# Small inputs in one load, a semaphore for the identity, half of the third weight matrix staged elsewhere, and a new order of work

### What does this kernel compute?

```python
x = x + tanh(g_xattn) * wkv(time_decay, time_first, layernorm(x), ctx)      # x: (8, 256, 512)
x = x + tanh(g_ffn)   * ffn(layernorm(x), w_gate, w_up, w_down, subln_weight)

def wkv(time_decay, time_first, k, v):       # a decayed scan over the 256 tokens, per channel
    # y_t = (sum_s<t of decayed e^k_s v_s + e^(u + k_t) v_t) / (the same without v)

def ffn(x, ...):                             # I = 2048
    gate, up = bit_linear(x, w_gate), bit_linear(x, w_up)
    activated = subln(up * relu(gate) ** 2, subln_weight)
    return bit_linear(activated, w_down)

def bit_linear(x, w):
    # x is rounded to 8 bits by the maximum of its row;
    # w is rounded to -1, 0, 1 times the mean of |w| over the whole matrix
```

### Which lines change?

Small inputs are joined: the decays, the first-token terms and the two gates, broadcast on the host, form one array of 128 x 10, which is loaded by the queue of ScalarE. The load of x for batch 0 is now the first of SyncE's queue. The identity has a semaphore of its own, for which TensorE waits; its 16-bit copy is made by GpSimd later, ahead of the first use. Two of the four chunks of the third matrix are staged in the memory that later holds the quantised activations and their transposition; the loads of these two wait for nothing, and the first quantised writes wait until the chunks have been read out. The order of loads, and that of the work of all five engines in the opening and in the loop, are changed. No piece of the work on the weights passes to another engine.

```diff
-        q16 = sb("q16", [P, 2, I], F16)
-        q_t = sb("q_t", [P, 2, IT, P], F16)
+        stage_q = sb("stage_q", [P, 2 * KT * CH])
+        q16 = stage_q[:, 0:KT * CH].bitcast(F16).rearrange("p (s i) -> p s i", s=2)
+        q_t = stage_q[:, KT * CH:2 * KT * CH].bitcast(F16).rearrange("p (s m t) -> p s m t", s=2, m=IT)
...
-            part = (stage_a, stage_b, stage_a)[w][:, j * KT * CH:(j + 1) * KT * CH]
+            part = (stage_a, stage_b, stage_q if j < 2 else stage_a)[w][:, j * KT * CH:(j + 1) * KT * CH]
...
-                if w == 2:
+                if w == 2 and j >= 2:
                     sp.wait_ge(w_landed[0][j], 16)
                     sp.wait_ge(w_whole[0][j], 1)
...
-            sp.dma_start(params[:, :], decay_first).then_inc(params_landed, 16)
             load_x(Batch(0))
             load_w(0, 1)
             load_x(Batch(1))
+            load_w(0, 3)
             load_v(Batch(0))
-            load_w(0, 3)
             load_w(0, 2)
             load_w(0, 0)
+            load_w(1, 2)
+            load_w(1, 1)
             load_w(1, 0)
-            load_w(1, 1)
-            load_w(1, 2)
+            load_w(2, 0)
             load_w(1, 3)
             load_v(Batch(1))
+            load_w(2, 1)
+            load_subln()
+            load_v_again(Batch(2))
             load_x_again(Batch(2))
-            load_v_again(Batch(2))
-            load_subln()
-            load_w(2, 1)
             load_w(2, 2)
             load_w(2, 3)
-            load_w(2, 0)
...
-            pe.wait_ge(consts_set, 3)
-            pe.wait_ge(params_landed, 64)
+            pe.wait_ge(consts_set, 2)
+            pe.wait_ge(ident_landed, 16)
...
-            sc.dma_start(gates[:, 0:1], g_xattn.partition_broadcast(P)).then_inc(params_landed, 16)
-            sc.dma_start(gates[:, 1:2], g_ffn.partition_broadcast(P)).then_inc(params_landed, 16)
-            sc.dma_start(ident[:, :], ident_in).then_inc(params_landed, 16)
+            sc.dma_start(params[:, :], small).then_inc(params_landed, 16)
+            sc.dma_start(ident[:, :], ident_in).then_inc(ident_landed, 16)
...
+            ln1_stats(Batch(0))
             clip_first()
-            ln1_stats(Batch(0))
+            fill_decay()
+            ln1_stats(Batch(1))
             weight_abs(0, 1)
-            fill_decay()
+            scan(Batch(0), 0, 0)
             times_v(Batch(0), 0)
-            scan(Batch(0), 0, 0)
             scan(Batch(0), 0, 1)
             numer_denom(Batch(0), 0)
-            ln1_stats(Batch(1))
+            scan(Batch(0), 1, 0)
+            weight_abs(0, 0)
             times_v(Batch(0), 1)
...
+            def narrow_ident():
+                pool.wait_ge(ident_landed, 16)
+                pool.tensor_copy(ident16[:, :], ident[:, :]).then_inc(ident16_set, 1)
...
-            pool.wait_ge(params_landed, 64)
-            pool.tensor_copy(ident16[:, :], ident[:, :]).then_inc(consts_set, 1)
...
```

In the loop, too, the same calls stand in another order, here TensorE's:

```diff
                     gate_up(nxt, 1, 0)
                 turn_q(b, 1, 0)
+                if n < B - 1:
+                    gate_up(nxt, 1, 1)
+                    gate_up(nxt, 1, 2)
                 if n < B - 2:
                     turn_y(third, 1)
-                if n < B - 1:
-                    gate_up(nxt, 1, 1)
                 turn_q(b, 1, 1)
                 down(b, 1)
-                if n < B - 1:
-                    gate_up(nxt, 1, 2)
+                if n < B - 2:
+                    turn_xq(third, 0)
+                if n < B - 1:
+                    gate_up(nxt, 1, 3)
```

More of the change, by code:

```diff
@@ L45, in after, with build @@
         return Batch(self.n + d)
-def build(nc, x, ctx_v, g_xattn, g_ffn, decay_first, w_gate_t, w_up_t, w_down_t, subln, ident_in, out):
+def build(nc, x, ctx_v, small, w_gate_t, w_up_t, w_down_t, subln, ident_in, out):
     B, T, C = x.shape
@@ L97, in build @@
         neg_half = sb("neg_half", [P, 2])
-        params = sb("params", [P, 2 * KT])
+        params = sb("params", [P, 2 * KT + 2])
         par_td, par_u = params[:, 0:KT], params[:, KT:2 * KT]
-        gates = sb("gates", [P, 2])
+        gates = params[:, 2 * KT:2 * KT + 2]
         tanh_g = sb("tanh_g", [P, 2])
@@ L157, in build @@
         params_landed = sem("params_landed")
+        ident_landed = sem("ident_landed")
+        ident16_set = sem("ident16_set")
         subln_landed = sem("subln_landed")
@@ L396, in turn_q @@
                     pe.wait_ge(q_done, g + 1)
+                if g == 0:
+                    pe.wait_ge(ident16_set, 1)
                 if h == 1:
@@ L436, in _ @@
             weight_total(0)
+            turn_y(Batch(0), 0)
             turn_exp(Batch(1), 0)
-            turn_y(Batch(0), 0)
+            weight_total(1)
             turn_y(Batch(0), 1)
-            weight_total(1)
             turn_exp(Batch(1), 1)
+            weight_total(2)
             turn_xq(Batch(0), 0)
-            weight_total(2)
             gate_up(Batch(0), 0, 0)
@@ L446, in _ @@
             gate_up(Batch(0), 0, 1)
-            gate_up(Batch(0), 0, 2)
             turn_xq(Batch(0), 1)
             turn_y(Batch(1), 0)
+            gate_up(Batch(0), 0, 2)
+            gate_up(Batch(0), 0, 3)
             turn_y(Batch(1), 1)
-            gate_up(Batch(0), 0, 3)
             gate_up(Batch(0), 1, 0)
-            turn_exp(Batch(2), 1)
             gate_up(Batch(0), 1, 1)
@@ L457, in _ @@
             gate_up(Batch(0), 1, 3)
+            turn_exp(Batch(2), 1)
             gate_up(Batch(1), 0, 0)
             turn_q(Batch(0), 0, 0)
+            gate_up(Batch(1), 0, 1)
             turn_q(Batch(0), 0, 1)
-            gate_up(Batch(1), 0, 1)
             gate_up(Batch(1), 0, 2)
@@ L471, in _ @@
             gate_up(Batch(1), 1, 1)
+            gate_up(Batch(1), 1, 2)
             turn_q(Batch(0), 1, 1)
             down(Batch(0), 1)
+            turn_exp(Batch(3), 1)
             turn_xq(Batch(2), 0)
-            gate_up(Batch(1), 1, 2)
-            turn_exp(Batch(3), 1)
             gate_up(Batch(1), 1, 3)
@@ L483, in _ @@
             gate_up(Batch(2), 0, 2)
+            turn_xq(Batch(2), 1)
             for n in range(1, B):
@@ L510, in _ @@
                     gate_up(nxt, 1, 3)
+                if n < B - 3:
+                    turn_exp(fourth, 1)
                 if n < B - 2:
@@ L518, in _ @@
                     turn_q(nxt, 0, 1)
+                if n < B - 2:
+                    gate_up(third, 0, 2)
+                if n < B - 1:
                     down(nxt, 0)
                 if n < B - 2:
-                    gate_up(third, 0, 2)
+                    turn_xq(third, 1)
         @block.scalar
         def _(sc):
-            sc.dma_start(gates[:, 0:1], g_xattn.partition_broadcast(P)).then_inc(params_landed, 16)
-            sc.dma_start(gates[:, 1:2], g_ffn.partition_broadcast(P)).then_inc(params_landed, 16)
-            sc.dma_start(ident[:, :], ident_in).then_inc(params_landed, 16)
+            sc.dma_start(params[:, :], small).then_inc(params_landed, 16)
+            sc.dma_start(ident[:, :], ident_in).then_inc(ident_landed, 16)
             def exp_k(b):
@@ L572, in evict_q @@
                     sc.wait_ge(down_done, g - 1)
+                else:
+                    sc.wait_ge(w_whole[2][1], 1)
                 sc.activation(q_t[:, s, h * IT // 2:(h + 1) * IT // 2, :], ps_q[:, :, :], ACT.Copy, bias=-ROUND16)\
@@ L635, in _ @@
             weight_abs(0, 3)
+            invert_denom(Batch(0), 0)
             weight_abs(0, 2)
-            invert_denom(Batch(0), 0)
+            weight_round(0, 0)
             invert_denom(Batch(0), 1)
+            weight_abs(1, 0)
             exp_k(Batch(1))
-            weight_abs(1, 0)
             weight_abs(1, 1)
+            weight_abs(1, 3)
+            ln2_center(Batch(0), 0)
             weight_round(0, 3)
+            weight_abs(2, 1)
             ln2_center(Batch(0), 1)
-            weight_round(0, 0)
@@ L645, in _ @@
-            ln2_center(Batch(0), 0)
-            weight_abs(1, 3)
             ln2_square(Batch(0), 0)
+            ln2_square(Batch(0), 1)
             weight_round(1, 1)
-            weight_abs(2, 1)
-            ln2_square(Batch(0), 1)
+            invert_denom(Batch(1), 0)
             weight_abs(2, 2)
-            invert_denom(Batch(1), 0)
+            weight_abs(2, 3)
             ln2_quant(Batch(0), 0)
-            weight_abs(2, 3)
+            exp_k(Batch(2))
             evict_xq(Batch(0), 0)
-            exp_k(Batch(2))
+            weight_round(2, 1)
@@ L657, in _ @@
+            invert_denom(Batch(1), 1)
             relu_square(Batch(0), 0, 0)
-            invert_denom(Batch(1), 1)
+            relu_square(Batch(0), 0, 1)
             ln2_quant(Batch(0), 1)
-            relu_square(Batch(0), 0, 1)
             weight_round(2, 0)
+            evict_xq(Batch(0), 1)
             relu_square(Batch(0), 0, 2)
+            relu_square(Batch(0), 0, 3)
             ln2_center(Batch(1), 0)
             ln2_square(Batch(1), 0)
-            evict_xq(Batch(0), 1)
-            relu_square(Batch(0), 0, 3)
```

(191 more changed lines are left out.)

34 lines of the change are left out of this document (13 added, 21 removed).

### What does the profiler show before the change?

One profiled execution on the slowest core, in us unless ns is written; L12 is line 12 of the kernel. 1 busy time (PEld: TensorE's weight loads), 2 busy tenths in 40 slices (PEclk: granted clock), 3 DMA queues, 4 the chain that ended last, 5 costly groups with the idle time before them and its releaser, 6 DMA issues.

```text
span 283.6 us, 4086 instructions
## 1 busy us (share of the span) xinstructions
PE 215.1 (76%) x1200; PEld 112.5 (40%) x1222; DVE 239.5 (84%) x449; ACT 238.3 (84%) x382; POOL 206.2 (73%) x259
## 2 busy tenths in 40 slices
PE   0020401288487999999999998999999999999865
PEld 0010301124143555455545553554455454544332
DVE  1699799999999899999999999999999965664661
ACT  1558985788879989999999999999999988979651
POOL 0204845989988987899689779978996788868920
PEclk9999999999979999999999999999999999999999
DMA  3999799303100111320402040204000010100001
GB/s 101 386 387 386 257 346 371 144 0 112 39 0 0 41 37 21 127 77 0 120 31 74 0 150 2 77 1 148 37 2 37 0 39 1 38 29 12 37 0 74
DMA packets 15781, 26.53 MB, mean 94 GB/s; under 512 B 1168, under 2 KB 5392, under 8 KB 15632
## 3 DMA queue, kind: packets, MB, share of 16 engines
q1 hardware_dynamic: 15328, 26.22, 26.5%
q10 hardware_dynamic: 432, 0.07, 0.1%
HBM read 22.09 MB, written 4.19 MB: 93 GB/s over the span
## 4 chain that ended last, share of the span: by engine, by line
DVE 26%; ACT 17%; issue 16%; PE 16%; POOL 12%; DMA 10%; SPq 0%; ACTq 0%; DVEq 0%; POOLq 0%
POOL stage_b L1147 5%; DMA stage_a<-w_down_t 5%; DVE am L817 5%; PE ps_gu L379 5%; PE ps_gu L387 4%; ACT q_t L573 4%; ACT relu_sq L591 3%; PE ps_out L420 3%; DMA x_in<-x 3%; DVE hist L751 3%; DVE stage_b L812 3%; POOL ratio L1131 3%; DMA ident<-ident_in 2%; DVE ratio L762 2%; DVE ratio L766 2%
## 5 line engine op out<-in xcount | busy, mean ns | idle before, releaser
L1147 POOL TENSOR_TENSOR stage_b<-stage_b,subln_b 128x512 f32<-128x512 f32 x64 | 83.8, 1321 | 9.1 <-DVE stage_b L812 8.0
L379 PE MATMUL ps_gu<-wg,xq_t 128*128 128x512 bf16 x242 | 65.3, 388 | 6.3 <-DVE stage_b L812 5.1
L387 PE MATMUL ps_gu<-wu,xq_t 128*128 128x512 bf16 x248 | 65.7, 385 | 0.8 <-DVE wu L894 0.3
L420 PE MATMUL ps_out<-wd,q_t 128*128 128x512 f16 x256 | 59.5, 380 | 2.0 <-ACT q_t L573 1.9
L812 DVE TENSOR_TENSOR stage_b<-ps_gu,relu_sq 128x512 f32<-128x512 f32 x64 | 43.7, 683 | 8.2 <-ACT relu_sq L593 8.1
L591 ACT ACTIVATE relu_sq<-ps_gu 128x512 f32<-128x512 f32 x64 | 37.5, 586 | 6.7 <-PE ps_gu L379 6.6
L593 ACT ACTIVATE relu_sq<-relu_sq 128x512 f32<-128x512 f32 x64 | 40.5, 632 | 2.0
L817 DVE TENSOR_REDUCE am<-stage_b 128x1 f32<-128x2048 f32 x15 | 34.2, 2279 | 4.7 <-POOL stage_b L1147 4.7
L387 PEld LDWEIGHTS ps_gu<-wu,xq_t 128*128 128x128 bf16 x256 | 24.9, 99 | 32.2 <-DVE wu L894 1.4
L379 PEld LDWEIGHTS ps_gu<-wg,xq_t 128*128 128x128 bf16 x256 | 23.9, 99 | 30.6 <-DVE stage_b L812 8.0
L420 PEld LDWEIGHTS ps_out<-wd,q_t 128*128 128x128 f16 x256 | 23.3, 98 | 31.4 <-ACT q_t L573 8.1
(11 more groups left out here) (98 smaller groups left out, 372.6 us busy)
## 6 DMA issues: line engine op xcount, KB each, us to landing
x_in<-x SPq DMA_DIRECT2D x8, 512.0 KB, 4.2
stage_a<-w_gate_t SPq DMA_DIRECT2D x4, 1024.0 KB, 12.7
v_in<-ctx_v SPq DMA_DIRECT2D x8, 512.0 KB, 3.6
stage_b<-w_up_t SPq DMA_DIRECT2D x4, 1024.0 KB, 14.3
stage_a<-w_down_t SPq DMA_DIRECT2D x4, 1024.0 KB, 10.9
out<-out_sb SPq DMA_DIRECT2D x16, 256.0 KB, 3.6
subln_b<-subln SPq DMA_DIRECT2D x1, 1024.0 KB, 7.4
ident<-ident_in ACTq DMA_DIRECT2D x1, 64.0 KB, 7.0
```

Of the source, the lines that this page charges most:

```text
L379: last = pe.matmul(gate_bank(g)[:, :], xq_t[:, b.parity, k, s * P:(s + 1) * P], wg[:, k, j * CH:(j + 1) * CH], start=(k == 0), stop=(k == ...
L387: last = pe.matmul(up_bank(g)[:, :], xq_t[:, b.parity, k, s * P:(s + 1) * P], wu[:, k, j * CH:(j + 1) * CH], start=(k == 0), stop=(k == KT ...
L420: last = pe.matmul(ps_out[:, :], q_t[:, s, m, :], wd[:, m, :], start=(m == 0), stop=(m == IT - 1))
L1147: pool.tensor_tensor(act_g[:, s, c], act[:, s, c], subln_b[:, c], ALU.mult).then_inc(act_g_done, 1)
```

### What were the times without the change?

| | before |
|---|---|
| median of 3 runs | 286.38 us (285.63 to 287.29) |
| the profiled execution's own time | 285.66 us |
| its span in the trace | 283.6 us |
| TensorE matmuls busy | 215.1 us (76%) |
| VectorE busy | 239.5 us (84%) |
| ScalarE busy | 238.3 us (84%) |
| GpSimd busy | 206.2 us (73%) |

### Did it help?

The kernel now needs 2.9% less time.

The changed kernel takes 277.63 us (median of 4 runs, 277.27 to 278.27), against 286.0 us before: the ratio is 0.9707, with a 95% interval of 0.9671 to 0.9743. That is 8.4 us less, at the fast edge of the forecast range and 1.7 times the forecast gain of 4.9 us.

The account below looks back on a forecast made before the run. VectorE was taken to bound the opening, its 13.6 us idle up to 95 us capping the gain. Terms 2.2 + 2.7 = 4.9 us took 286.4 to 281.5 us, range 277.5 to 285.0 us.

Parts of the forecast that it names:

- 2.2 us for the small loads: Opening: VectorE's first parameter read no longer waits for the identity (8.60 us), starting near 6.4 us; 2.2 us gained.
- 2.7 us for the third matrix with the new order: Opening: half the third matrix goes to free memory earlier, so its reductions fill VectorE's idle gaps; 2.7 us gained.
- nothing for the loop: Loop and end: no difference expected; the opposing risk was 1.1 us waits in six full batches, 6.6 us lost.
- The opening is VectorE's, and what it saves reaches the end.: Up to about 95 us: VectorE's 13.6 us idle bounds the gain, and savings there should reach the end.
- TensorE's 24.69 us of 25 us in one stretch: From 95 us on: TensorE is busy 24.69 of 25 us, so what the opening saves should reach the end.

### Why was the prediction right in direction and too small?

The main cause, for half of the gain: the two gates are no longer loaded by broadcast to 128 partitions. With the small loads alone put back the changed kernel took 281.78 us instead of 277.63 us, and the kernel before with the small loads alone changed took 282.13 us instead of 286.1 us, so 4.0 to 4.15 us of 8.4 us. With only the two broadcasts added back, into memory that nothing reads, it took 281.69 us. Of the other half, 1.5 to 1.7 us are won behind the first down product by the order of the loop; the remaining 2.6 to 2.9 us, by difference, belong to the staging and the orders of work in the opening together. Against a forecast of 2.2 us for the small loads, 2.7 us for the third matrix with the new order and nothing for the loop, the first and the last term were too small. Both misses lie on the same side, and the measured time lies inside the range by only 0.13 us; that it lies inside is partly luck.

Point by point:

1. *The opening is VectorE's, and what it saves reaches the end.* Right in the main. VectorE's idle time up to 95 us fell by 5.6 us (13.6 to 8.0 us) and the first down product came 6.6 us earlier. With the small loads put back VectorE started 4.2 us later, the first gate product was 4.2 us later and the whole 4.15 us slower. But the opening is not VectorE's to its end: with the old order of the loops and of TensorE's work just ahead of them, the first gate product came only 0.3 us later (54.78 us) and the first down product 2.8 us later (point 4).

2. *The wait for the identity is worth 2.2 us, because x and the small load must still land near 6.4 us.* This is the term of the sum that was most wrong, both in size (4.0 to 4.15 us were measured) and in cause. The profile before names the identity because it came last of those that the instruction waited for, at 8.60 us. But x itself landed 7.1 us after it was issued, at about 8.4 us. With the small loads put back into the changed kernel, which reads x first, VectorE still waited until 8.60 us, for x. A semaphore of its own for the identity could therefore have won little alone, by an estimate from these rows 0.5 us at most: VectorE's sums over x began at 8.91 us before, and x was there at 8.4 us. What won the 4 us is that the loads beside and behind the broadcasts land sooner: before, in the first 9 us (KB, us to landing),

```profile
ident<-ident_in ACTq DMA_DIRECT2D x1, 64.0 KB, 7.0
gates<-g_xattn ACTq DMA_DIRECT2D x1, 0.5 KB, 2.1
params<-decay_first SPq DMA_DIRECT2D x1, 4.0 KB, 2.7
gates<-g_ffn ACTq DMA_DIRECT2D x1, 0.5 KB, 5.7
```

and after,

```profile
ident<-ident_in ACTq DMA_DIRECT2D x1, 64.0 KB, 3.4
params<-small ACTq DMA_DIRECT2D x1, 5.0 KB, 1.8
```

A load of 0.5 KB took 5.7 us to land, more than three times as long as one of 5 KB after. The busy share of the transfer engines, in tenths, and the rate of all transfers in the first 9 us, in 40 slices of 0.225 us, before and then after:

```profile
DMA  0000000002101100003373278989899999999999
GB/s 0 0 0 0 0 0 0 0 0 8 3 2 3 5 0 0 0 0 27 55 82 37 55 237 300 373 328 357 296 394 419 396 405 419 400 412 407 400 410 428
```

```profile
DMA  0000000139749999999999999999999999999999
GB/s 0 0 0 0 0 0 0 9 68 165 118 164 419 410 419 400 321 389 355 373 400 382 391 391 391 419 419 373 419 392 382 410 382 419 391 373 401 382 400 391
```

Before, at most 8 GB/s move until 4.0 us and at most 82 GB/s until the twenty-fourth slice (5.2 us), although three large loads were issued by 2.8 us; after, the rate reaches 419 GB/s in the thirteenth slice (2.7 us) and stays above 320 GB/s. The Trainium skill, "DMA: Bandwidth & Descriptors", section "Specifications", says that transfers under 512 B fall short of the line rate; the trace agrees only in part: with the packets of 4 bytes ahead the rate is 8 GB/s and less until 4.0 us, but the joined load, 5 KB in 128 packets, has packets of 40 bytes and lands in 1.8 us. So the size of the packets alone does not explain it. Nor are the transfer engines busy with the small packets in the kernel before: their busy share is two tenths or less until 4.0 us. What holds the large loads back in that time no run here shows, and why x lands 1.25 us later behind the broadcasts when it is first in its queue and 4.2 us later when it is second stays open.

3. *The third matrix, landing earlier, fills gaps and with the new order is worth 2.7 us.* By difference about right: 8.4 us less 4.0 to 4.15 us for the small loads and 1.5 to 1.7 us for the loop leave 2.6 to 2.9 us. The mechanism fits too: from 25 to 95 us VectorE's idle time fell by 2.1 us, from 4.5 to 2.4 us. But a difference is no test of it, and the parts can't be separated cleanly. With the old staging alone the kernel lost 2.6 us (280.25 us); VectorE stood still 2.71 us for a chunk that its new order takes early. So in the new order the staging is needed; what it would bring in the old order was not run. The order of the opening alone was not run either.

4. *In the loop no difference.* Wrong by 1.5 to 1.7 us. With the loops and TensorE's last part of the opening put back in the old order the kernel took 281.27 us, 3.6 us more. In the profiled executions (spans of 280.0 and 275.5 us) 1.7 us of the difference are lost behind the first down product and 2.8 us ahead of it. In the loop the new order puts a gate and an up product between the second transposition and the down product of a batch's first tile, and one more pair between the two transpositions of its second tile. So ScalarE, which empties the bank of the transpositions, is done more often by the time that TensorE needs it: TensorE's wait ahead of the down products went from 1.9 us in seven places to 0.6 us in one, and back to 1.4 us in four with the old order. In the opening a gate and an up product stand between the two transpositions, where TensorE had waited 2.06 us before and waited 1.21 us with the old order put back. The trace before had all these waits, in the loop and in the opening, here one of each:

```profile
88.96 0.61 PE L406 MATMUL ps_turn_q<-ident,q 128*128 128x128 f16 x8 [2.06 <-ACT q_t L573]
...
145.11 1.90 PE L420 MATMUL ps_out<-wd,q_t 128*128 128x512 f16 x8 [0.15 <-ACT q_t L573]
```

The prediction took TensorE's 24.69 us of 25 us in one stretch as full, while the next five had between 23.82 and 24.38 us.

5. What the prediction did not speak of at all: a stretch at half the clock. Before, after TensorE had waited 2.8 us at 76 us, its clock fell to the lower level (1.2 GHz) for a few microseconds; the two kernels between 80 and 84 us (stretch, its length, busy time of TensorE, its weight loads, VectorE, ScalarE and GpSimd, granted clock, share of DMA, GB/s), before and then after:

```profile
80.00:84.00 4.00, 4.00 (x15) 2.06 (x13) 3.82 (x7) 2.28 (x5) 3.32 (x5) 0.57 0.00 0
```

```profile
80.00:84.00 4.00, 2.52 (x22) 1.47 (x22) 4.00 (x9) 2.51 (x5) 3.83 (x5) 1.00 0.00 0
```

At 0.57 of the clock, 4 us do the work of 2.3 us by estimate, so 1.7 us of work are lost while the engine counts as fully busy. The changed kernel was granted 1.00 to 0.998 of the clock in three of four runs (spans 275.5, 275.5, 275.8 us) and 0.994 in one (276.2 us); with the old staging it was 1.00 twice (277.5 and 277.7 us) and 0.994 twice (279.2 and 279.9 us). The executions with the stretch are thus 0.4 to 0.7 us longer in the one kernel and 1.5 to 2.4 us in the other. This is a part of why the single losses, 4.15 + 2.6 + 3.6 = 10.4 us, add up to more than 8.4 us: the clock was 0.994 or less in two of four executions with the old staging and in all four with the old order of the loop. With the small loads put back it was so in one of four, as in the changed kernel, so this does not touch their 4.15 us. How much of the excess the clock makes, and how much is that the parts overlap, was not measured. The Trainium skill, "TensorE: Matmul & The Clock Gate", Part 1, says that the gate follows how busy the array was; the fall behind a wait agrees with it, and no run here tests it by itself. A single wait does not decide it: the clock also fell behind a wait of 1.63 us with the small loads put back, and did not fall in the changed kernel behind waits of 1.65 and 1.48 us, nor behind one of 2.3 us with the joined load ahead of x.

### What carries over to other kernels?

A load of a scalar to all partitions by broadcast is not a small load: two of 0.5 KB each at the head of a queue cost 4.1 us here, and joining them on the host to a load that is needed anyway took that away. When a wait lists several transfers, the one that the profile names is only the last, and it says nothing about the others; look up when each of them landed before pricing the removal of one. The wait for a transposition bank that another engine must empty can be hidden by placing an independent product between the filling and the next use. Such waits, often of 0.15 us each, can be found in the profile place by place, where the busy time of the whole loop hides them.

### What did the runs show of the hardware that was not expected?

Two loads of 128 packets of 4 bytes held back transfers that were issued beside them on another queue: x, second in its queue both times, took 7.1 us from issue to landing with them and 3.3 us without; first in its queue, it took 4.8 us with them and 3.5 us without. A load of 5 KB issued behind them in the same queue took 7.7 us instead of 1.8 us. In the kernel before, the transfer engines were meanwhile two tenths busy or less until 4.0 us.

The granted clock of TensorE fell to 1.2 GHz for a few microseconds in a kernel that is otherwise at full clock: after a wait of 2.8 us in the kernel before, of 1.63 us with the small loads put back, and of 1.50 and then 1.21 us with the old order of the loop, but not after 1.65 us in the changed kernel or 2.3 us with the joined load ahead of x. Executions of one program differ in it, and with it by up to 2.4 us.
